# Third attention: one transposing transfer for the probabilities of two heads

### What does this kernel compute?

```python
q = (x @ Wq + bq).reshape(1, B * N, H, hd)
kv = (cond @ Wkv + bkv).reshape(1, -1, 2, H, hd)
...
q = _fq_sym(q, axis=-1)
k = _fq_sym(k, axis=-1)
v = _fq_sym(v, axis=2)
attn = jnp.einsum('bhqd,bhkd->bhqk', q, k)
attn = jax.nn.softmax(attn.astype(jnp.float32), axis=-1)
attn = _fq_unsigned(attn, axis=-1)
out = jnp.einsum('bhqk,bhkd->bhqd', attn, v)
out = jnp.transpose(out, (0, 2, 1, 3)).reshape(B, N, C)
return out @ Wp + bp
```

### What does the change do?

SyncE issues a transfer only after every odd head: it takes two neighbouring slots of the ring `pi` and writes the two slots of `pT`. A pair has one semaphore where every slot had its own, so the value products of both heads wait for the whole pair. The arithmetic, the rings and TensorE's order stay as they are.

```diff
-        turned = [c.sem(st, f"turned{b}") for b in range(RING2)]
+        turned = [c.sem(st, f"turned{b}") for b in range(RING2 // 2)]
...
                 def values(i, h):
-                    pe.wait_ge(turned[h % RING2], 16 * (rounds * i + h // RING2 + 1))
+                    pe.wait_ge(turned[h % RING2 // 2], 16 * (rounds * i + h // RING2 + 1))
...
                 def turn(i, h):
+                    if h % 2 == 0:
+                        return
+                    b = h % RING2 - 1
                     sp.wait_ge(exp_done, i * H + h + 1)
                     wait(sp, v_done, i * H + h - RING2 + 1)
-                    sp.dma_start_transpose(pT[:, h % RING2, :].rearrange("p (k q) -> p k q", k=NT),
-                                           pi[:, h % RING2, :].bitcast(BF16)).then_inc(turned[h % RING2], 16)
+                    sp.dma_start_transpose(pT[:, b:b + 2, :].rearrange("p h (k q) -> p (h k) q", k=NT),
+                                           pi[:, b:b + 2, :].rearrange("p h n -> p (h n)").bitcast(BF16)
+                                           ).then_inc(turned[b // 2], 16)
...
                 def exps(i, h):
                     act.wait_ge(m_ready, i * H + h + 1)
-                    wait(act, turned[h % RING2], 16 * (rounds * i + h // RING2))
+                    wait(act, turned[h % RING2 // 2], 16 * (rounds * i + h // RING2))
```

### What did one profiled run look like?

The page is one execution under the profiler, slowest core; times in us unless marked ns, Lnnn a source line. Parts: engine busy times, 40 slices in busy tenths (PEclk is TensorE's granted clock), DMA queues, the critical chain, the costliest instruction groups (busy, mean ns, idle before and its releaser), DMA issues. The chain is left out here.

```text
span 1793.5 us, 24149 instructions
## 1 busy us (share of the span) xinstructions
PE 1435.8 (80%) x8078; PEld 990.7 (55%) x8078; DVE 1065.3 (59%) x2547; ACT 715.7 (40%) x1397; POOL 528.3 (29%) x756
## 2 busy tenths in 40 slices
PE   4899986499999759756777449658899999967696
PEld 2656565255555545442333347335678778855595
DVE  2676763522222253578888452778999898863223
ACT  2444541011111321158898211057677676741110
POOL 1121210000000010101111131558878898833011
PEclk9899996699999979885555569869999999977898
DMA  5000000233232001029999725311110010013581
GB/s 201 1 0 0 0 0 23 65 95 90 82 98 66 1 28 52 9 47 157 179 186 180 199 81 173 107 35 36 60 32 19 23 36 2 1 41 135 224 304 62
DMA packets 182062, 140.33 MB, mean 78 GB/s; under 512 B 143084, under 2 KB 161356, under 8 KB 179660
## 3 DMA queue, kind: packets, MB, share of 16 engines
q1 hardware_dynamic: 175292, 102.23, 23.5%
q0 software_dynamic: 5728, 33.95, 5.3%
q10 hardware_dynamic: 944, 2.91, 0.4%
HBM read 94.09 MB, written 9.31 MB: 58 GB/s over the span
## 5 line engine op out<-in xcount | busy, mean ns | idle before, releaser
L2255 POOL TENSOR_SCALAR qs<-qs,neg_mean,rstdh 128x128 f32<-128x128 f32 x384 | 217.8, 581 | 3.4
L857 PE MATMUL psum<-xT,wgu 128*128 128x512 f32 x384 | 175.6, 601 | 4.8 <-DMA wd<-in_L_dn 4.8
L242 POOL TENSOR_TENSOR rstd<-ve,mhalf 128x4 f32<-128x4 f32 x20 | 20.5, 1026 | 525.0 <-DVE ve L228 525.0
L2837 DVE TENSOR_REDUCE m<-psum 128x1 f32<-128x1024 f32 x128 | 151.5, 1219 | 29.6 <-PE psum L2761 27.9
L2807 ACT ACTIVATE pi<-psum,nb,sq 128x1024 uint16<-128x1024 f32 x128 | 153.0, 1199 | 22.1 <-POOL nb L2825 21.1
L890 DVE TENSOR_TENSOR hT<-psum,silu 128x512 f32<-128x512 f32 x48 | 33.2, 691 | 187.1 <-ACT silu L880 187.1
L857 PEld LDWEIGHTS psum<-xT,wgu 128*128 128x128 f32 x384 | 74.0, 193 | 78.9 <-issue 71.3
L880 ACT ACTIVATE silu<-psum 128x512 f32<-128x512 f32 x48 | 28.7, 597 | 221.2 <-PE psum L857 221.2
L177 PE MATMUL psum<-ident,norm 128*128 128x128 f32 x144 | 34.6, 427 | 88.9 <-ACT norm L257 68.7
L2761 PE MATMUL psum<-kT,qT 64*128 64x512 bf16 x256 | 77.0, 600 | 28.6 <-ACT pi L2807 25.8
L1763 POOL TENSOR_TENSOR rstdh<-veh,mhalf 128x4 f32<-128x4 f32 x40 | 40.3, 1007 | 183.6 <-DVE veh L1672 183.6
(11 more groups left out here) (373 smaller groups left out, 3249.9 us busy)
## 6 DMA issues: line engine op xcount, KB each, us to landing
experts<-in_L_w SPq DMA_DIRECT2D x16, 608.0 KB, 6.3
wgu<-in_L_gu SPq DMA_DIRECT2D x30, 256.0 KB, 2.6
by_row<-L_comb SPq DMA_DIRECT2D x16, 384.0 KB, 4.1
by_row<-L_comb SPq DMA_DIRECT2D x16, 256.0 KB, 4.3
raw<-in_L_wproj SPq DMA_DIRECT2D x8, 512.0 KB, 3.6
L_outs<-xg SPq DMA_DIRECT2D x31, 128.0 KB, 3.0
wd<-in_L_dn SPq DMA_DIRECT2D x24, 128.0 KB, 2.5
L_wq<-in_L_wq SPq DMA_DIRECT2D x1, 2048.0 KB, 20.9
```

Of the source, the lines that this page charges most:

```text
L857: last = nc.tensor.matmul(c.psum[:, 2 * half + side, :], wgu[:, u, k, side * P:(side + 1) * P], c.xT[:, k, half * HALF:(half + 1) * HALF], ...
L2255: last = g.tensor_scalar(part, part, neg_mean[:, n % 2, col:col + 1], rstd[:, n % 2, col:col + 1], ALU.add, ALU.mult)
L2837: g.tensor_reduce(m[:, h:h + 1], c.psum[:, 2 * ((i * H + h) % 3):2 * ((i * H + h) % 3) + 2, :], XY, ALU.max).then_inc(max_ready, 1)
```

### What were the times without the change?

| what | value |
|---|---|
| three runs | 1786.22, 1794.45, 1795.17 us |
| profiled execution | 1795.22 us |
| its span | 1793.5 us |
| busy over the span: PE, DVE, ACT, POOL | 80%, 59%, 40%, 29% |
| mean granted TensorE clock | 0.858 of full speed |
| 812 to 835 us: PE, DVE, ACT busy | 15.12, 20.91, 21.40 of 23 us |
| 881 to 904 us: PE, DVE, ACT busy | 15.86, 18.23, 18.40 of 23 us |
| granted clock in these two stretches | 0.50 |
| DMA share in them | 0.98, 1.10 |

### What did the forecast say?

Three things of nearly equal pace were taken to bound the third attention: exponential, maximum and transfer queue, with TensorE awaiting the transfer's delay. Eight tiles at 1.1 us more and a later last transfer gave about 9 us: 1803 us, range 1785 to 1821.

### Did it help?

Slower: a run takes 1.2% more time than it did.

The changed kernel is slower: 1812.92 us median (1804.04 to 1819.14, four runs) beside 1790.34 us, a ratio of 1.0122, 95% interval [1.0067, 1.0177]. Run again beside the last experiment it took 1813.02 us against 1797.6 us, a ratio of 1.0078 [1.0058, 1.0099]. The profiled executions span 1811.0 us after and 1793.5 us before, 17.5 us apart.

The account below looks back on a forecast made before the run.

Parts of the forecast that it names:

- The products wait for the turned probabilities 84 times, 68.4 us in all: Third attention before the change: TensorE's products wait for turned probabilities 84 times, 68.4 us in all.
- Before, the loop is 7.2 us over seven heads, 1.03 us a head, and is not the limit: Third attention before: transfer 3.3, product 0.4, scores to exponential 3.5 us; 1.03 us a head, against the engines' 1.2 us.
- A pair holds the queue for 2.5 us and lands after 4.5 us: SyncE's paired transfer: holds the queue about 2.5 us; lands after 4.5 us, 3.3 us plus 1.2 us for the second head.
- The loop closes over six heads, no longer seven, with 8.4 us or 1.40 us a head: Third attention after: even head also awaits the odd head's exponential; 8.4 us over six heads, 1.40 us each, above 1.2 us.
- If half of the pauses at the end of a tile stay, a tile takes 24.2 us, 1.1 us more than before: Row tile of sixteen heads: 23.1 us today, including about 3.5 us of end pauses; with half kept, 24.2 us.
- the 22.4 us of the loop: Third attention after the change: the time sixteen heads need at the loop's 1.40 us a head, without pauses at a tile's end.
- About 9 us in all, 1803 us: Whole kernel: eight tiles at 1.1 us more each and a later last transfer give about 9 us; 1803 us predicted.
- The other side: one large transfer lands after 3.7 us, and the time ends near 1784 us: Paired transfer with half the fixed cost: queue keeps up with the exponential, product waits shrink; no separate chance given.

Follow-up runs that it names:

- the last experiment: The kernel before with one edit: an even head's value product also waits for its odd partner's single transfer; 1800.2 us beside 1797.6 us, ratio 1.0009.

### Why the prediction came out as it did

The main cause, outright: a pair of heads turned by one transfer lands 4.4 us after it is issued behind its second head's exponential, and the exponential six heads later hangs on it. One turn of that loop took 8.32 us in the trace of the changed kernel, 1.39 us a head, while ScalarE and VectorE need about 1.2 us, and no such turn took less than 8.2 us, where the kernel before had some of 7.2 us. So ScalarE and VectorE can no longer do six heads in a row at their own pace: on the mean the exponentials came 1.55 us apart, before 1.44 us. The third attention, from its first exponential to its last value product, grew from 189.1 us to 202.7 us in one profile and 205.3 us in another; the whole kernel took 1.0122 [1.0067, 1.0177] of the time before in one comparison and 1.0078 [1.0058, 1.0099] in another. With the same paired transfer and the value product lagging eight heads, not six, the stage took 182.8 us and the kernel 0.9976 [0.9945, 1.0008] of the time before; with seven heads it took 189.1 us and 1.0003 [0.9975, 1.003]. The lag of eight with single transfers gave nothing (1.0017 [0.9991, 1.0042]). So the delay is the cause, and not the rate of the transfers.

The time came out inside the stated range, 1785 to 1821 us, but that is 18 us to either side: the sum had a loss of about 9 us, and the two comparisons measured 22.6 and 15.4 us. Step by step:

- *The products wait for the turned probabilities 84 times, 68.4 us in all.* That is what TensorE's weight loads waited. With the waits of the products themselves it was 94.9 us in 121 waits.
- *Before, the loop is 7.2 us over seven heads, 1.03 us a head, and is not the limit.* The sum leaves out the wait in SyncE's queue. A transfer was issued 1.7 us after the end of its exponential on the mean, and 123 of the 127 issues after the first began within 0.15 us of the end of the one before. With that wait the loop is 1.7 + 7.2 = 8.9 us, 1.27 us a head (an estimate from these figures), so it already lay near the engines' pace. A pair was issued 0.2 us after its second exponential: the change put a longer loop in the place of a full queue.
- *A pair holds the queue for 2.5 us and lands after 4.5 us.* The landing was right, 4.4 us. The queue was held for 1.99 us, so the change did relieve the queue. The gain shows only where the delay is hidden: at a lag of eight heads the stage is 182.8 us with pairs and 188.4 us with single transfers, by one profile each. The Trainium skill's page "DMA: Bandwidth & Descriptors", section "Anatomy of one DMA — SWDGE (gpsimd) path", puts a fixed cost of about 2.0 us on a DMA, for transfers issued by GpSimd. These transfers are SyncE's, so the figure is one of another path; here twice the size moved the landing from 3.3 to 4.4 us, which by an estimate from these two medians leaves 2 x 3.3 - 4.4 = 2.2 us as the part that does not grow.
- *The loop closes over six heads, no longer seven, with 8.4 us or 1.40 us a head.* Right in its sum: 8.32 us and 1.39 us. But the six heads alone do not give the loss of the pair. With single transfers whose even head only waits for its partner's landing, the stage grew by 3.9 us and the time was 1.0009 [0.9992, 1.0025] of that before; with single transfers issued in twos after the odd head, the stage grew by 4.8 us and the time was 1.0071 [1.0042, 1.01]. The stage's growth of 13.6 to 16.2 us came with the longer landing. How the loss divides between the wait for the partner and the landing stays open: the last of these times is not told apart from the pair's 1.0078 [1.0058, 1.0099], and no run changed the landing alone.
- *If half of the pauses at the end of a tile stay, a tile takes 24.2 us, 1.1 us more than before.* The term was too small. The exponentials of the changed kernel run from 811.5 to 1007.8 us, before from 811.1 to 994.2 us; that is (196.3 - 183.1) / 8 = 1.65 us more a tile. Counted from the 22.4 us of the loop, 24.7 us a tile (sixteen times the mean of 1.55 us) leaves 2.3 us of pauses, two thirds of the 3.5 us and not half.
- *About 9 us in all, 1803 us.* The measured median is 1812.92 us, 22.6 us above the kernel before of the same comparison; the second comparison gave 15.4 us. The mis-sized term is the stage, with 13.6 and 16.2 us in the two profiles. Another 3.4 us of the 17.5 us between the first two profiles lie after it, in unchanged code at a lower granted clock; that stretch was as slow with pairs at a lag of seven heads, which lost no time, so those are not shown to be the change's.
- *The other side: one large transfer lands after 3.7 us, and the time ends near 1784 us.* It did not come, since the landing was 4.4 us. But with the value product eight heads late the pairs give back the whole loss.

### What carries over to other kernels?

Joining two transfers in a loop lengthens the delay of the first member by its partner's work and by the larger transfer; price it as the loop's turn over the steps it spans, and compare that with the pace of the busiest engine, not with the queue's busy time. The difference is not the loss, though, where something else held the loop before: here it is 1.39 us beside 1.2 us a head, but with the full queue of single transfers the mean was 1.44 us, and it became 1.55 us. Where buffers allow, move the consumer later together with the joining: here one step gave back the loss. The Trainium skill's page "DMA: Bandwidth & Descriptors", section "Rules for kernel authors", says to issue a DMA early and wait for it late so that its fixed cost is hidden; the runs with a later value product agree for the pairs (125.2 us of waits on `pT` became 36.0 us).

### What did the runs show of the hardware that was not expected?

- One transposing transfer of 128x2048 two-byte elements costs less of the queue than two of 128x1024: 1.99 us beside 2 x 1.29 us in the median. With the value product eight heads late, where 34 of the 63 later issues follow directly on the one before, it is 2.31 us, still less than two.
- The granted TensorE clock of the same work differs from one execution to another, and its time by several us. The two stretches from the feed-forward behind the third attention into the fourth attention took 236.7 us in the kernel before (mean clocks 0.81 and 0.94), 240.1 us in the changed kernel, 245.7 us in the same kernel run again and 246.4 us with single transfers issued late (0.77 and 0.92). Some 550 us of work ahead of the third attention, which no edit here can reach, took 552.4 us at 0.88 in the first profile of the changed kernel and 555.9 us at 0.87 in the second. What sets it was not tried; it means that a difference of a few us is not read from the time of one profiled execution.
